# Attention scores by pairs of heads, each head on 64 rows of the array

**Profiler page.** One profiled execution on the slowest core, in us unless ns is written; L12 is line 12 of the kernel. 1 busy time (PEld: TensorE's weight loads), 2 busy tenths in 40 slices (PEclk: granted clock), 3 DMA queues, 4 the chain that ended last, 5 costly groups with the idle time before them and its releaser, 6 DMA issues.

```text
span 4275.4 us, 81554 instructions
## 1 busy us (share of the span) xinstructions
PE 4117.0 (96%) x27603; PEld 2510.2 (59%) x27603; DVE 2786.4 (65%) x4762; ACT 2046.6 (48%) x3423; POOL 407.8 (10%) x192
## 2 busy tenths in 40 slices
PE   3999999999999999999999999999999999999998
PEld 1555655656656665656555666565656556656665
DVE  4766666666657666676666667666666666667665
ACT  0245454554545445454544555455454444545444
POOL 3010001000100010010000100010010001000100
PEclk6799999999999999999999999999999999999999
DMA  3212332133223322322232223212422232223222
GB/s 92 53 36 44 78 51 54 36 72 62 39 59 62 61 42 51 76 41 53 57 59 53 41 65 66 54 36 59 74 39 54 46 67 56 39 68 61 53 42 46
DMA packets 134189, 234.72 MB, mean 55 GB/s; under 512 B 45700, under 2 KB 86684, under 8 KB 133724
## 3 DMA queue, kind: packets, MB, share of 16 engines
q1 hardware_dynamic: 114320, 226.43, 26.8%
q10 hardware_dynamic: 19404, 2.41, 0.5%
HBM read 23.95 MB, written 14.14 MB: 9 GB/s over the span
## 4 chain that ended last, share of the span: by engine, by line
PE 90%; DVE 5%; DMA 2%; issue 1%; ACT 1%; SPq 0%; POOL 0%; ACTq 0%; DVEq 0%; POOLq 0%
PE ps_s L855 32%; PE ps_m L831 19%; PE ps_u L866 18%; PE ps_m L823 9%; PE ps_m L789 4%; DVE mx L608 3%; PE ps_m L885 2%; PE ps_m L798 2%; DMA rsum<-rec_b 1%; PE ps_m L838 1%; PE ps_m L871 1%; DVE rel_b L603 1%; PE ps_m L754 1%; ACT rel_a L459 1%; PE ps_m L778 1%
## 5 line engine op out<-in xcount | busy, mean ns | idle before, releaser
L498 ACT ACTIVATE probs<-ps_s 128x512 f32<-128x512 f32 x3072 | 1793.1, 598 | 1611.8 <-PE ps_s L855 1035.4
L608 DVE TENSOR_REDUCE mx<-ps_m 128x1 f32<-128x512 f32 x3136 | 2043.8, 685 | 312.9 <-PE ps_m L831 300.8
L831 PE MATMUL ps_m<-kk,qa 128*128 128x512 f32 x3136 | 1350.2, 444 | 26.0 <-DVE rel_b L603 19.9
L855 PE MATMUL ps_s<-qa,kk 128*128 128x512 f32 x3072 | 1281.5, 417 | 19.0 <-issue 18.8
L855 PE MATMUL ps_s<-qb,kk 128*128 128x512 f32 x3072 | 1225.3, 399 | 0.0
L831 PEld LDWEIGHTS ps_m<-kk,qa 128*128 128x128 f32 x3136 | 593.2, 193 | 692.5 <-issue 434.4
L866 PE MATMUL ps_u<-probs,vv 128*32 128x512 f32 x6176 | 839.3, 616 | 26.7 <-DVE att L704 26.2
L855 PEld LDWEIGHTS ps_s<-qa,kk 128*128 128x128 f32 x3072 | 589.4, 192 | 211.6 <-issue 84.8
L855 PEld LDWEIGHTS ps_s<-qb,kk 128*128 128x128 f32 x3072 | 589.5, 192 | 108.8
L603 DVE TENSOR_TENSOR rel_b<-ps_m,rel_a 128x512 fp32r<-128x512 f32 x200 | 183.2, 917 | 519.5 <-ACT rel_a L459 519.5
L823 PE MATMUL ps_m<-qx,tab 128*128 128x32 bf16 x9600 | 426.9, 205 | 31.5 <-POOL qx L416 31.2
(11 more groups left out here) (85 smaller groups left out, 1229.3 us busy)
## 6 DMA issues: line engine op xcount, KB each, us to landing
qa<-rel_a SPq DMA_DIRECT2D x392, 128.0 KB, 3.1
qb<-rel_b SPq DMA_DIRECT2D x98, 512.0 KB, 12.7
qa<-qk_a SPq DMA_DIRECT2D x392, 64.0 KB, 2.6
qb<-qk_b SPq DMA_DIRECT2D x98, 256.0 KB, 6.7
out_x<-xtok SPq DMA_DIRECT2D x17, 768.0 KB, 3.9
kk<-qk_a SPq DMA_DIRECT2D x196, 64.0 KB, 2.5
kk<-qk_b SPq DMA_DIRECT2D x196, 64.0 KB, 2.6
xtok<-out_x SPq DMA_DIRECT2D x9, 768.0 KB, 4.9
```

Source lines behind the costliest of these rows:

```text
L498: nc.scalar.activation(probs[:, unit % RING, HALF * step:HALF * step + HALF], ps_s[n % BANKS][:], ACT.Exp).then_inc(exp_done, 1)
L608: nc.vector.tensor_reduce(mx[:, j, n // 2, n % 2:n % 2 + 1], bank[no % BANKS][:], AX.X, ALU.max).then_inc(free[no % BANKS], 1)
L831: nc.tensor.matmul(dst[:], qa[p][:, j, P * (n // 2):P * (n // 2) + P], kk[p][:, j, HALF * (n % 2):HALF * (n % 2) + HALF], start=True, stop ...
L855: last = nc.tensor.matmul(ps_s[n % BANKS][:], kk[p][:, j, P * c:P * c + P], stack[:, j, cols], start=m == 0, stop=m == 1)
```

**Timings so far.**

- time, median of 3: 4278.44 us (4268.58 to 4289.18)
- the profiled execution: 4277.18 us, span 4275.4 us
- TensorE matmul (PE) busy: 4117.0 us, 96%
- TensorE weight load (PEld) busy: 2510.2 us, 59%
- VectorE (DVE) busy: 2786.4 us, 65%
- ScalarE (ACT) busy: 2046.6 us, 48%
- GpSimd (POOL) busy: 407.8 us, 10%
- granted TensorE clock, mean: 0.965
- chain of waits, by engine: PE 90%, DVE 5%, DMA 2%, issue 1%, ACT 1%
- chain of waits, by line: scores L855 32%, row maxima L831 19%, output part L866 18%, relative scores L823 9%

**Reference program.**

```python
# x: (8, 32, 32, 192)
for layer in (L0, L1):
    y = group_norm(x, 32)
    q, k, v = heads(y @ qkv_w + qkv_b)                 # 12 heads x 16 channels
    s = (q * 16 ** -0.5) @ k.T                         # 1024 x 1024 per head
    s = s + rel_h[:, :, None] + rel_w[:, None, :]      # q . Rh by row distance, q . Rw by column distance
    x = x + (softmax(s) @ v) @ proj_w + proj_b
```

**Modification.** The four heads of a group become two pairs (`PAIRS`). The rows of the array are cut in two sets of 64 (`TILE`), and each head of a pair has one set. A score tile is now the sum of three matmuls over 64 rows (`ka` with `qa`, `kb` with `qb`, `kc` with `qc`) and a row-maximum tile one (`qa` with `ka`); the two heads of a pair are issued alternately, into two PSUM banks. The unit becomes a pair of heads, one chunk of 128 keys and one half of the queries; the order of the loop is half, chunk, pair. The output part (`pv`) runs once for each chunk and half, in every second unit, and `ps_u` is copied out in two halves. A `max` piece takes two of the three shared banks, and the table places 32 of them in units 4 to 29. The stacks are filled by 38 DMAs a group instead of 28, issued after the maxima of the next group instead of before them.

```diff
+def pair_pieces():
+
+    return [("max", (jj, n)) for jj in range(PAIRS) for n in range(2 * CHUNKS)]
+
+
+def width(piece):
+
+    return 2 if piece[0] == "max" else 1
 
...
+    rest = pair_pieces()
+    room = {u: 2.1 - sum(DVE_US[kind] for step in at[u] for kind, _ in step) - EXTRA_US.get(u, 0)
+            for u in range(FIRST_MAX, LAST_MAX + 1)}
+    every, due, total = len(rest) / sum(room.values()), 0, len(rest)
+    for u in range(FIRST_MAX, LAST_MAX + 1):
+        for step in (1, 2):
+            due += room[u] * every / 2
+            while rest and total - len(rest) < due - 0.2:
+                at[u][step].append(rest.pop(0))
+                if rest and rest[0] == ("max", (1, 3)):
+                    at[u][step].append(("turn", 0))
+    at[LAST_MAX][2] += rest
+    at[LAST_MAX + 1][1].insert(0, ("turn", 1))
     return at
...
-        qa = [sb(f"qa{p}", [P, HPG, T], F32R) for p in range(2)]
-        qb = [sb(f"qb{p}", [P, HPG, T], F32R) for p in range(2)]
-        kk = [sb(f"kk{p}", [P, HPG, T], F32R) for p in range(2)]
+        qa = [sb(f"qa{p}", [P, PAIRS, 2, T], F32R) for p in range(2)]
+        qb = [sb(f"qb{p}", [P, PAIRS, T], F32R) for p in range(2)]
+        qc = [sb(f"qc{p}", [P, PAIRS, T], F32R) for p in range(2)]
+        ka = [sb(f"ka{p}", [P, PAIRS, T], F32R) for p in range(2)]
+        kb = [sb(f"kb{p}", [P, PAIRS, T], F32R) for p in range(2)]
+        kc = sb("kc", [P, T], F32R)
...
+                    for t in range(2):
+                        j, r = 2 * jj + t, TILE * t
+                        q_head = qk_a[j:GC:HPG, :].rearrange("c (a t) -> c a t", a=1).to_broadcast([HD, 2, T])
+                        w_head = rel_a[0][j:P:HPG, :].rearrange("k (a t) -> k a t", a=1).to_broadcast([W, 2, T])
+                        for dst, src in ((qa[p][r:r + HD, jj], q_head), (ka[p][r:r + HD, jj], qk_a[GC + j:P:HPG, :]),
+                                         (qa[p][r + HD:r + 48, jj], w_head),
+                                         (qa[p][r + 48:r + TILE, jj, 0], rel_a[1][j:GC:HPG, :]),
+                                         (qa[p][r + 48:r + TILE, jj, 1], rel_a[1][GC + j:P:HPG, :])):
+                            sp.dma_start(dst.bitcast(F32), src).then_inc(a_placed[jj], 16)
                 sp.wait_ge(qkb_ready, done + 1)
...
+                for piece in range(9):
+                    for t in range(2):
+                        r, q, k = TILE * t, slice(t, GC, 2), slice(GC + t, P, 2)
+                        dst, src = ((qb[p][r:r + 16], qk_a[q, :]), (qb[p][r + 16:r + 32], qk_b[q, :]), (qb[p][r + 32:r + 48], qk_b[q, :]),
+                                    (kb[p][r:r + 16], qk_b[k, :]), (kb[p][r + 16:r + 32], qk_a[k, :]), (kb[p][r + 32:r + 48], qk_b[k, :]),
+                                    (qc[p][r:r + 32], rel_b[0][t:P:2, :]),
+                                    (qb[p][r + 48:r + 64], rel_b[1][t:GC:2, :]),
+                                    (qc[p][r + 32:r + 48], rel_b[1][GC + t:P:2, :]))[piece]
+                        sp.dma_start(dst.bitcast(F32), src).then_inc(b_placed, 16)
...
+                    if s < GPR - 1:
+                        read(sp, BODY_NO[s, ("rel", 3)], i)
+                        fill_stacks(s % 2, group + 2)
+                    else:
+                        with sp.If(i < ROUNDS - 1):
+                            read(sp, BODY_NO[s, ("rel", 3)], i)
+                            fill_stacks(s % 2, group + 2)
 
...
+                        if step == 0:
+                            for n in (2 * unit, 2 * unit + 1):
+                                act.wait_ge(scores_ready, i * (GPR * UNITS * 2) + n + 1)
+                                if n >= HPG:
+                                    act.wait_ge(pv_done, i * (GPR * CHUNKS * 2) + n // HPG)
+                                nc.scalar.activation(slot(n), ps_s[n % BANKS][:], ACT.Exp).then_inc(exp_done, 1)
                         for kind, arg in BODY[s][u][step]:
...
+            def row_max(jj, n, no, i):
+                for t in range(2):
+                    written(dve, no + t, i)
+                    at = CHUNKS * t + n // 2
+                    nc.vector.tensor_reduce(mx[:, jj, at, n % 2:n % 2 + 1], bank[(no + t) % BANKS][:], AX.X,
+                                            ALU.max).then_inc(free[(no + t) % BANKS], 1)
...
+            def copy_u(g, half, before):
+
+                dve.wait_ge(pv_done, before * (2 * CHUNKS) + (10 if half == 0 else 2))
+                cols = slice(HALF * half, HALF * half + HALF)
+                nc.vector.tensor_copy(att[:, g, cols], ps_u[:, cols]).then_inc(u_copied, 1)
...
+            def scores_for_max(jj, n, p, group, no, i):
+
                 if n == 0:
-                    pe.wait_ge(ak_placed[j], 16 * N_AK * (group + 1))
-                dst = bank_for(no, i)
-                nc.tensor.matmul(dst[:], qa[p][:, j, P * (n // 2):P * (n // 2) + P], kk[p][:, j, HALF * (n % 2):HALF * (n % 2) + HALF],
-                                 start=True, stop=True).then_inc(full[no % BANKS], 1)
-
-            def turn_max(j, group, no, i):
-                pe.wait_ge(max_ready, HPG * group + j + 1)
...
-            def scores(s, u, half, group, i):
-
-                c, j, p = u // HPG, u % HPG, s % 2
-                n = 2 * (s * UNITS + u) + half
-                if u == 0 and half == 0:
+            def scores(s, u, group, i):
+
+                half, c, jj, p = u // (2 * CHUNKS), u % (2 * CHUNKS) // 2, u % 2, s % 2
+                n = 2 * (s * UNITS + u)
+                if u == 0:
                     pe.wait_ge(b_placed, 16 * N_B * (group + 1))
-                if c == 0 and half == 0:
-                    pe.wait_ge(max_placed[j], 16 * (group + 1))
-                exps(i * (2 * GPR * UNITS) + n + 1 - BANKS)
-                cols = slice(HALF * half, HALF * half + HALF)
-                for m, stack in enumerate((qa[p], qb[p])):
-                    last = nc.tensor.matmul(ps_s[n % BANKS][:], kk[p][:, j, P * c:P * c + P], stack[:, j, cols],
-                                            start=m == 0, stop=m == 1)
-                last.then_inc(scores_ready, 1)
-
-            def pv(s, c, half, first, last_chunk):
+                if u < 2:
+                    pe.wait_ge(max_placed[jj], 32 * (group + 1))
+                exps(i * (2 * GPR * UNITS) + n + 2 - BANKS)
+                cols, keys = slice(HALF * half, HALF * half + HALF), slice(P * c, P * c + P)
+                for m, (k, q) in enumerate(((ka[p][:, jj, keys], qa[p][:, jj, c // (CHUNKS // 2), cols]),
+                                            (kb[p][:, jj, keys], qb[p][:, jj, cols]), (kc[:, keys], qc[p][:, jj, cols]))):
+                    for t in range(2):
+                        rows = tile_rows(t)
+                        one = nc.tensor.matmul(ps_s[(n + t) % BANKS][:], k[rows], q[rows], start=m == 0, stop=m == 2)
+                        if m == 2:
+                            one.then_inc(scores_ready, 1)
+
+            def pv(s, half, c, first, last_chunk):
 
                 p = s % 2
                 cols = slice(HALF * half, HALF * half + HALF)
                 for j in range(HPG):
                     r = slice(HROWS * j, HROWS * j + HROWS)
-                    slot = (s * UNITS + c * HPG + j) % RING
-                    last = nc.tensor.matmul(ps_u[r, cols], vv[p][:, c, r], probs[:, slot, cols], start=first, stop=last_chunk)
+                    n = 2 * (s * UNITS + half * 2 * CHUNKS + 2 * c) + j
+                    last = nc.tensor.matmul(ps_u[r, cols], vv[p][:, c, r], slot(n), start=first, stop=last_chunk)
                 last.then_inc(pv_done, 1)
 
...
                     for u, step in ((u, step) for u in range(UNITS) for step in range(3)):
-                        c, j = u // HPG, u % HPG
-                        if step < 2:
-                            scores(s, u, step, group, i)
-                        elif j in (1, 2):
-                            exps((group * UNITS + c * HPG) * 2 + j - 2)
-                            if u == HPG + 1:
-                                pe.wait_ge(u_copied, group + 1)
+                        half, c = u // (2 * CHUNKS), u % (2 * CHUNKS) // 2
+                        if step == 0:
+                            scores(s, u, group, i)
+                        elif step == 2 and u % 2 == 1:
+                            exps(group * UNITS * 2 + 2 * (u - 1))
+                            if c == 1:
+                                pe.wait_ge(u_copied, 2 * group + half + 1)
                             if c == 0:
-                                pv((s - 1) % GPR, CHUNKS - 1, j - 1, False, True)
+                                pv(s if half else (s - 1) % GPR, 1 - half, CHUNKS - 1, False, True)
                             else:
-                                pv(s, c - 1, j - 1, c == 1, False)
+                                pv(s, half, c - 1, c == 1, False)
                         for kind, arg in BODY[s][u][step]:
```

(133 more changed lines are left out.)

64 lines of the change are left out of this document (22 added, 42 removed).

**Predicted.** TensorE was taken to bound the group loop (86 of about 87 us); 14.6 us saved per group, less 5 and 1 to 2 us of waits, leaves 8.4 us, times 48: 400 us, so 3875 us, range 3700 to 4090.

**Outcome.** Run time went up by 27.9%.

The kernel takes 5471.11 us (median of four runs, 5453.11 to 5472.96) against 4273.51 us for the kernel before, timed in turn with it: a ratio of 1.279, 95% interval 1.274 to 1.285. It is 28% slower, and the forecast was 9% faster.

A forecast was written before the change was run, and what follows sets the result against it.

The forecast's parts named there:

- a couple of half-height matmuls on disjoint rows runs side by side in one step of 0.23 us: Group loop, scores and row maxima: two 64-row matmuls share one step, giving 128 steps per group instead of 192.
- The rival named as the strongest: Group loop: 256 weight loads per group, 0.19 us each, no longer hidden; kernel near 4500 us; slower in all given 0.07.
- the sum's silence on transfers: Group loop: the sum said output part, relative scores and projections stay, and gave no term for transfers.
- The forecast's 1 to 2 us a group for waits on VectorE's maxima: Group loop: 1 to 2 us per group added for VectorE, with maxima arriving in couples over three banks.
- VectorE's 61 us against a group of 73: Group loop: VectorE's unchanged 61 us of work per group now stands against some 73 us.
- The forecast's 5 us a group for ScalarE's exponentials: Score couples wait for the previous couple's first exponential: TensorE idles about 0.4 us, some 12 times a group, 5 us.
- 4117 - 700: Group loop: 64 fewer TensorE steps save 14.6 us per group, about 700 us over 48 groups.
- 158 + 48 x 6.5: Group loop: added TensorE idling per group, 5 us for exponentials plus 1 to 2 us for VectorE, over 48 groups.
- The saving of 64 steps a group: Scores and row maxima: 96 + 32 = 128 steps instead of 192, saving 14.6 us per group.

**Why the prediction was wrong.**

The main cause of the measured outcome is that the write-back of the reciprocal row sums is held up behind the fills, the transfers that place the stacks of a later group. The change raised the fills of a group from 28 to 38 transfers and, counted by the sizes in the page, from 3.6 to 4.9 MB (before: 4 heads of 512 KB and 1536 KB of rest parts; after: 4 of 576 KB and 2560 KB). In one group looked at they are issued from 1938 us on and keep the DMA engines full from 1944 until 1980 (share 1.04); in the kernel before the engines had a share of 0.41 until the write-back was issued, and 1.05 only after it. The two 16 KB transfers of the write-back, which TensorE needs for the `norm` pieces that spread the reciprocals, came behind most of the fill: their packets began a median 9.8 us after the issue instead of 1.2 and ended after 21 us instead of 3. TensorE stood still for 692 us in 48 stops, with its clock at half level after each. With the last 16 of the 38 issued behind the write-back, and nothing else changed, the kernel took 4708 us instead of 5471, and that wait was 6 us. What of the delay is due to the size of the fill and what to its new place against the write-back, no run took apart.

Step by step:

- That a couple of half-height matmuls on disjoint rows runs side by side in one step of 0.23 us was right. The kernel after starts its couples that way (the distances of the last three rows are 0.24 us):

```profile
2002.37 0.51 PE L878 MATMUL ps_m<-ka,qa 64*128 64x512 f32 x2
2002.71 0.40 PE L906 MATMUL ps_s<-qa,ka 64*128 64x512 f32 x2
2002.95 0.40 PE L906 MATMUL ps_s<-qb,kb 64*128 64x512 f32 x2
2003.19 0.40 PE L906 MATMUL ps_s<-qc,kc 64*128 64x512 f32 x2
```

- The rival named as the strongest, weight loads of the two row sets coming one after the other, did not happen. A way to the slow side by transfers was not named at all.
- The step that failed is the sum's silence on transfers: it took the output part, the projections and all that feeds them as staying as they are, and so put the wait for the reciprocal sums at nothing. It measured 692 us, 14.4 us a group. The kernel before waited for the write-back for only 24 us, so its row did not stand out; but the diff makes the fills of a group 36% larger, while the time until TensorE needs the sums (unit 10 of 32) was forecast to shrink with the group.
- The forecast's 1 to 2 us a group for waits on VectorE's maxima were too small. TensorE waited 319 us in all, 6.6 us a group. The estimate set VectorE's 61 us against a group of 73, an average; the maxima may stand in units 4 to 29 only, and there VectorE was busy for 97% of one stretch of 8 us, in the kernel with the last 16 fills moved. Other places for the maxima within these units left the wait as it was (328 and 327 us). With the fills cut to 8 columns, reductions over a quarter of the columns took the time from 4533 to 4199 us.
- The forecast's 5 us a group for ScalarE's exponentials were too large: 134 us in all, 2.8 us a group.
- The clock was taken as staying. Its time at the lower level went from 300 us (4275 x 2 x 0.035) to about 1690 us, and was still 911 us (4697 x 2 x 0.097) with the last 16 fills moved.
- A term was missing: 0.1 us when a score couple or the output part follows a maximum couple. In the rows above the distance is 0.34 us and not 0.23. By the start times of all matmuls at full clock, the median distances in the kernel before and in the kernel with the last 16 fills moved are (ns, count):

```
                                              before        fills moved
row maximum, then the next score tile         233 x2104     333 x647
row maximum, then the output part             326 x574      422 x358
score tile, then another full-height piece    234 x572      323 x492
```

A score couple follows a maximum couple 800 times in the run and the output part follows one 416 times; at 0.10 us that makes some 120 us. The 528 switches of the last row make some 50 us.

Together they account for most of the kernel with its fills moved. The forecast implies a busy time of TensorE of 4117 - 700 = 3417 us. By the trace TensorE was busy for 765 us at the lower clock, against 219 us in the kernel before; half of the difference (273), and the switches (120 and 50), give 3860 us, and 3973 were measured. The 113 us between them are not shown by a run. An estimate covers them: a couple's record lasts 0.40 us and the next couple starts 0.24 us after it, so each stop adds about 0.16 us of busy time, and the 874 stops for maxima, exponentials, `qa<-rel_a` and `nmax` (558, 233, 40 and 43) would make 140 us. The idle time was forecast as 158 + 48 x 6.5 = 470 us and was 724. The saving of 64 steps a group is real and is spent on these. The Trainium skill, "TensorEngine Tiling (Array Packing)", section "PSUM Bottleneck", says that tiling speeds up TensorE but not the emptying of PSUM, which may then become the limit. The trace agrees for the row maxima, with 319 us of waits, and less so for the exponentials, with 134 us.

What stays open: why the load of the first score couple is not started under the maximum couple ahead of it (it starts 0.11 us after it, where the kernel before started it together with the matmul ahead). Both couples are half-height, so a change of the matmuls' height is no explanation, and no run took it apart. The 763 us are better known: in the profiled executions 674 us less idle time and 100 us less busy time for the same work, at a clock of 0.903 instead of 0.846.

**What to carry to other kernels.**

When a change adds to bulk transfers, look for the small transfer that an engine waits for, even where the profile before shows no wait for it: compare when it is issued with how much has been given out ahead of it, and issue bulk that nobody needs yet behind it. When TensorE's work shrinks, put the work of its consumers against the stretches in which they may do it and not against the mean of the loop, and price each stop twice, once as idle time and once as time at the lower clock.

**What the hardware showed.**

- Two matmuls of 64x512 on disjoint row sets and different PSUM banks start within a few ns of each other (median 4 ns within the scores, by the start times of the kernel after) and hold TensorE for 0.23 to 0.24 us, as one of 128x512 does; their weight loads, 0.19 us each, overlap too.
- The fills moved no faster at a higher DMA share: 137 GB/s at a share of 1.04 after, 133 GB/s at 0.41 and 119 GB/s at 1.05 in the kernel before. Two transfers of 16 KB, cut into 256 packets of 128 bytes on another queue, needed 21 us from their issue to their last packet among packets of 4096 bytes, against 3 to 4 us (medians) in the kernel before and with the last 16 fills moved behind them.
- The same matmuls took TensorE 4073, 3973, 3897 and 3735 us of busy time at a mean granted clock of 0.846, 0.903, 0.918 and 0.947, as its idle time fell from 1398 to 724, 634 and 462 us.
